# First maxima over the last four chunks, and an up routing whose weights stay in place

**Profiler page.** One profiled execution on the slowest core, in us unless ns is written; L12 is line 12 of the kernel. 1 busy time (PEld: TensorE's weight loads), 2 busy tenths in 40 slices (PEclk: granted clock), 3 DMA queues, 4 the chain that ended last, 5 costly groups with the idle time before them and its releaser, 6 DMA issues. The chain is left out here.

```text
span 2709.3 us, 53308 instructions
## 1 busy us (share of the span) xinstructions
PE 2508.7 (93%) x22674; PEld 1582.9 (58%) x22674; DVE 1753.1 (65%) x2931; ACT 1343.2 (50%) x2196; POOL 333.3 (12%) x191
## 2 busy tenths in 40 slices
PE   6999999999998989999999999988979798888887
PEld 4522222222222655555579999977445687878785
DVE  1878888888881654323359999983779344545455
ACT  3477777777777651111136666653222243434343
POOL 4300000000000031000000000000204434242420
PEclk8999999999999989999999999989989699999998
DMA  6542313232201100000000000010011223232320
GB/s 174 146 59 25 48 25 45 28 40 32 25 1 30 49 32 0 1 1 0 1 1 1 1 1 1 1 37 1 0 55 73 91 66 100 77 100 80 96 81 18
DMA packets 84963, 111.19 MB, mean 41 GB/s; under 512 B 19060, under 2 KB 67831, under 8 KB 82167
## 3 DMA queue, kind: packets, MB, share of 16 engines
q1 hardware_dynamic: 84726, 107.79, 16.8%
HBM read 82.19 MB, written 25.17 MB: 40 GB/s over the span
## 5 line engine op out<-in xcount | busy, mean ns | idle before, releaser
L418 DVE TENSOR_REDUCE top<-scores 128x1 f32<-128x1024 f32 x512 | 602.7, 1218 | 120.4 <-PE scores L254 120.2
L401 ACT ACTIVATE XT<-front 128x512 f32<-128x512 f32 x1024 | 552.8, 600 | 155.2 <-PE front L265 142.6
L254 PE MATMUL scores<-ks,qs 96*128 96x512 bf16 x1024 | 342.8, 382 | 17.5 <-DMA ks<-k_parts 12.6
L265 PE MATMUL front<-qs,ks 99*128 99x512 bf16 x1024 | 347.8, 384 | 10.5 <-DMA qs<-top_rows 6.0
L265 PEld LDWEIGHTS front<-qs,ks 99*128 99x128 bf16 x1024 | 97.6, 97 | 326.7 <-ACT XT L401 238.1
L1050 ACT ACTIVATE early<-early,shift 128x1024 f32<-128x1024 f32 x128 | 147.1, 1149 | 142.4 <-DVE early L1064 142.0
L935 DVE SCALAR_TENSOR_TENSOR early<-pu,bu,sg 128x512 f32<-128x512 f32 x64 | 48.0, 751 | 258.9 <-PE pu L862 258.9
L918 ACT ACTIVATE sg<-pg,bg 128x512 f32<-128x512 f32 x64 | 44.0, 687 | 309.1 <-PE pg L862 309.1
L1153 PE MATMUL pgt<-ident,spare 128*128 128x128 f32 x1536 | 186.6, 279 | 6.7 <-DVE spare L1082 5.0
L1153 PEld LDWEIGHTS pgt<-ident,spare 128*128 128x128 f32 x1536 | 180.6, 193 | 14.1 <-DVE spare L1093 7.2
L254 PEld LDWEIGHTS scores<-ks,qs 96*128 96x128 bf16 x1024 | 100.2, 98 | 113.5 <-DMA ks<-k_parts 13.0
(11 more groups left out here) (320 smaller groups left out, 4179.1 us busy)
## 6 DMA issues: line engine op xcount, KB each, us to landing
qs<-q_parts SPq DMA_DIRECT2D x96, 128.0 KB, 5.7
ks<-k_parts SPq DMA_DIRECT2D x96, 128.0 KB, 6.2
expert_slot<-in_b_up SPq DMA_DIRECT2D x4, 2048.0 KB, 8.2
expert_slot<-in_a_up SPq DMA_DIRECT2D x4, 2048.0 KB, 10.5
hot_d<-kept_xt SPq DMA_DIRECT2D x128, 64.0 KB, 2.1
expert_slot<-in_route_down SPq DMA_DIRECT2D x4, 2048.0 KB, 11.4
q_parts<-spare SPq DMA_DIRECT2D x16, 384.0 KB, 2.9
k_parts<-spare SPq DMA_DIRECT2D x16, 384.0 KB, 3.0
```

What stands on the lines that cost most here:

```text
L254: mm = pe.matmul(scores[:, slot, half * CH:(half + 1) * CH], qs[0:STACK, u % SLOTS, h, q * P:(q + 1) * P], ks[0:STACK, u % SLOTS, h, half ...
L265: pe.matmul(scores_t[:, n % BANKS, :], ks[0:ROWS, u % SLOTS, h, kb * P:(kb + 1) * P], qs[0:ROWS, u % SLOTS, h, qh * CH:(qh + 1) * CH], sta ...
L401: act.activation(probs[:, t % DEPTH, h, :], scores_t[:, n % BANKS, :], ACT.Exp, scale=float(HD) ** -0.5).then_inc(probs_ready, 1)
L418: dve.tensor_reduce(top[:, n % TOPS:n % TOPS + 1], scores[:, slot, :], AX.X, ALU.max).then_inc(job_read, 1)
```

**Old kernel.**

| | us |
|---|---|
| median of 3 runs | 2714.09 (2709.71 to 2716.16) |
| the profiled execution | 2711.37 |
| its span | 2709.3 |
| PE busy | 2508.7 (93%) |
| VectorE busy | 1753.1 (65%) |
| ScalarE busy | 1343.2 (50%) |
| GpSimd busy | 333.3 (12%) |
| granted TensorE clock, mean | 0.967 |

**Reference program.**

```python
# layer 0, first block: 16 heads of width 16, W_* of shape (16, 256, 16)
Q, K, V = (einsum('bsd,hdk->hbsk', x, W) for W in (W_query, W_key, W_val))
attn = softmax(einsum('hbqk,hbnk->hbqn', Q, K) / 4)
x = layernorm(x + einsum('hbqv,hve->bqe', einsum('hbqn,hbnv->hbqv', attn, V), W_out))
...
# layer 1, last block: pairs of tokens' rows, 64 experts, top 2
def kmoe(x_flat, W_router, A, B, scale, bias, d_in1, d_in2, d_out1, d_out2, top_k):
    logits = x_flat @ W_router.T                     # (tokens, 64)
    vals, idx = top_k(logits, 2); probs = softmax(vals)
    Y = einsum('nkoi,nij,nkpj->nkop', A[idx], x_flat.reshape(-1, d_in1, d_in2), B[idx])
    return einsum('nkop,nk->nop', Y, probs) * scale + bias
h = gelu(kmoe(x.reshape(-1, 1024), W_up, A_up, B_up, ...))    # 1024 tokens of 32 x 32
x = layernorm(x + kmoe(h, W_down, A_down, B_down, ...))
```

**Change tried.** In the projections the 40 first tops are taken over chunks 4 to 7, 2 or 3 to a step, instead of over chunks 3 to 7; unit 1 is loaded one piece to a step instead of two, unit 2 after the projections; the first unit's negated maxima are sent after step 30 instead of step 29 (steps count from 0). In the Kronecker stage the router's weights become the stationary side: 16 matmuls of 512 columns in two column halves, one copy to SBUF and four turns, in place of 64 matmuls of 64 columns. The picks of blocks 0 and 1 come first, those of the other six after the first one-hot rows. The odd parts of the first chunk's tokens have a room of their own.

```diff
--- before.py
+++ after.py
@@ -103,7 +103,8 @@
     TOP = 4
     PER = 2 * DT
     FIRST = 2 * PER + 1
-    EARLY = NC - LEAD // (2 * PER)
+    EARLY = NC // 2
+    TAKE = (NC - EARLY) * PER
     ROW = H0 * (HD + 1)
     FAR = QT + N // ROW
     with ExitStack() as ctx:
@@ -146,6 +147,10 @@
         o_out = m.sem("o_out")
         block = ctx.enter_context(nc.Block())
 
+        def early_tops(n):
+            n -= EARLY * PER
+            return range(LEAD * n // TAKE, LEAD * (n + 1) // TAKE) if n >= 0 else ()
+
         def tops_of(t):
 
             first = LEAD + t * PER_STEP
@@ -199,12 +204,11 @@
                     if FIRST <= n < FIRST + 4:
                         load(0, range((n - FIRST) * 3, (n - FIRST + 1) * 3))
                     if FIRST + 4 <= n < FIRST + 16:
-                        for j in range((n - FIRST - 4) * 2, (n - FIRST - 3) * 2):
-                            load(1 + j // 12, [j % 12])
-                    if n == NC * PER - 3:
+                        load(1, [n - FIRST - 4])
+                    if n == NC * PER - 2:
                         send_top(0)
             wait_kept(NC)
-            for u in range(3, SLOTS - 1):
+            for u in range(2, SLOTS - 1):
                 load(u)
             for u in range(UNITS):
                 if u + SLOTS - 1 < UNITS:
@@ -317,12 +321,10 @@
                         turn(c + 1, o // 2)
                     project(c, o)
                     project_values(c, o)
-                    if c >= EARLY:
-                        for n in range(2):
-                            top = (c - EARLY) * 2 * PER + o * 2 + n
-                            slot = job_bank()
-                            top_half(top, slot, 0)
-                            top_half(top, slot, 1)
+                    for early in early_tops(c * PER + o):
+                        slot = job_bank()
+                        top_half(early, slot, 0)
+                        top_half(early, slot, 1)
             pe.wait_ge(ones_ready, SLOTS)
             pe.wait_ge(rest_ready, NC * PER)
             pe.wait_ge(v_copied, NC * DEPTH)
@@ -442,9 +444,8 @@
                         dve.wait_ge(low_ready, n - DEPTH + 1)
                     dve.tensor_tensor(rest[:, n % DEPTH, :], pp[:, n % DEPTH, :], parts[:, n % DEPTH, 0, :],
                                       ALU.subtract).then_inc(rest_ready, 1)
-                    if c >= EARLY:
-                        for half in range(2):
-                            take_top((c - EARLY) * 2 * PER + o * 2 + half)
+                    for early in early_tops(n):
+                        take_top(early)
             for t in range(TOTAL):
                 for n in tops_of(t):
                     take_top(n)
@@ -1918,6 +1919,7 @@
         zc = m.sb("zc", [P, TILES, D])
         tb = m.sb("tb_s", [P, BUFS, 2, T.CLASSES, K2, 2, W1])
         y = m.sb("y_s", [P, 2, W1, W1])
+        up_raw = y[:, 0, :, :].rearrange("p t n -> p (t n)")[:, 0:CH]
         best_u = m.sb("best_u", [P, BLOCKS, 8])
         place_u = m.sb("place_u", [P, BLOCKS, 8], U32)
         idx_u = m.sb("idx_u", [P, BLOCKS, K2])
@@ -1934,6 +1936,11 @@
         hot_d = m.sb("hot_d", [P, 2, 2, K2, 2, E])
         xs = hot_d[:, :, :, :, :, :].rearrange("p v r k u e -> p (v r k u e)").rearrange("p (q t n) -> p q t n", q=2, t=4)
         ohd = m.sb("ohd", [P, 2, 2, K2, P])
+        xs_more = ohd[:, :, :, :, :].rearrange("p v r k n -> p (v r k n)").rearrange("p (q t n) -> p q t n", q=2, t=4)
+
+        def part_room(c, part):
+            return xs_more if c == 0 and part % 2 else xs
+
         stats = m.sb("stats_s", [P, TILES, 6])
         total = m.sb("total_s", [P, TILES])
         diff = m.sb("diff_s", [P, TILES])
@@ -1947,12 +1954,14 @@
         pr = m.ps("pr_s", [P, 2, CH])
 
         gathered, kept_act, kept_dve = m.sem("gathered_k"), m.sem("kept_act_k"), m.sem("kept_dve_k")
+        xs_more_landed = m.sem("xs_more_landed_k")
         xs_landed, own_ready, xb_made, h_kept = m.sem("xs_landed_k"), m.sem("own_ready_k"), m.sem("xb_made_k"), m.sem("h_kept_k")
         slot_landed = [m.sem("slot0_landed_k"), m.sem("slot1_landed_k")]
         s1_ready, mid_act, mid_dve, s2_ready, biased, h_ready = (m.sem("s1_ready_k"), m.sem("mid_act_k"), m.sem("mid_dve_k"), m.sem("s2_ready_k"),
                                                          m.sem("biased_k"), m.sem("h_ready_k"))
         up_logits, hot_u_ready, hot_u_turned, ohu_ready = (m.sem("up_logits_k"), m.sem("hot_u_ready_k"),
                                                            m.sem("hot_u_turned_k"), m.sem("ohu_ready_k"))
+        up_kept, up_turned = m.sem("up_kept_k"), m.sem("up_turned_k")
         gap_ready, gate_ready = m.sem("gap_ready_k"), m.sem("gate_ready_k")
         logits_ready, logits_kept, logits_turned = m.sem("logits_ready_k"), m.sem("logits_kept_k"), m.sem("logits_turned_k")
         hot_d_ready, hot_d_turned = m.sem("hot_d_ready_k"), m.sem("hot_d_turned_k")
@@ -1970,17 +1979,21 @@
         @block.sync
         def _(sp):
             def tokens_in(c, part):
-                if part:
+                if c == 0:
+                    if part >= 2:
+                        sp.wait_ge(xb_made, (part - 1) * K2)
+                elif part:
                     sp.wait_ge(xb_made, (c * PARTS + part) * K2)
-                elif c:
+                else:
                     sp.wait_ge(hot_d_turned, 2 * c)
                 for g in range(4):
                     r2 = g // K2
                     rows = slice(c * T.ROWS + r2 * PAIRS, c * T.ROWS + (r2 + 1) * PAIRS)
                     for q in range(2):
                         q4 = part % 2 * 2 + q
-                        sp.dma_start(xs[g * W1:(g + 1) * W1, q, :, :],
-                                     kept_xt[q4 * W1:(q4 + 1) * W1, part // 2, :, rows]).then_inc(xs_landed, 16)
+                        sp.dma_start(part_room(c, part)[g * W1:(g + 1) * W1, q, :, :],
+                                     kept_xt[q4 * W1:(q4 + 1) * W1, part // 2, :, rows]
+                                     ).then_inc(xs_more_landed if c == 0 and part % 2 else xs_landed, 16)
 
             def residual_in(c):
                 for t4 in range(4):
@@ -2020,13 +2033,18 @@
         def _(pool):
             def spread(c):
                 for part in range(PARTS):
-                    pool.wait_ge(xs_landed, 16 * 8 * (c * PARTS + part + 1))
+                    if c == 0 and part % 2:
+                        pool.wait_ge(xs_more_landed, 16 * 8 * (part // 2 + 1))
+                    elif c == 0:
+                        pool.wait_ge(xs_landed, 16 * 8 * (part // 2 + 1))
+                    else:
+                        pool.wait_ge(xs_landed, 16 * 8 * (c * PARTS + part - 1))
                     for k in range(K2):
                         n = (c * PARTS + part) * K2 + k
                         if n:
                             pool.wait_ge(xb_made, n)
                         pool.tensor_scalar(xb[:, :, k * W1 + part * 8:k * W1 + part * 8 + 8],
-                                           xs[:, :, :, :].rearrange("p q t n -> p n (q t)"), own[:, k:k + 1], None,
+                                           part_room(c, part).rearrange("p q t n -> p n (q t)"), own[:, k:k + 1], None,
                                            ALU.mult).then_inc(xb_made, 1)
 
             def keep_hidden(c):
@@ -2058,12 +2076,16 @@
         def _(pe):
             def route_up():
                 pe.wait_ge(landed, 16 * LOADS)
-                for b in range(BLOCKS):
-                    for k in range(4 * DT):
-                        mm = pe.matmul(pr[:, 0, b * E:(b + 1) * E],
-                                       XT[:, k % DT, k // DT, b * P:(b + 1) * P], ru[:, k, :],
+                for k in range(4 * DT):
+                    for half in range(2):
+                        mm = pe.matmul(pr[half * E:(half + 1) * E, 0, :], ru[:, k, :],
+                                       XT[:, k % DT, k // DT, half * CH:(half + 1) * CH],
                                        start=(k == 0), stop=(k == 4 * DT - 1))
                 mm.then_inc(up_logits, 1)
+                pe.wait_ge(up_kept, 1)
+                for n in range(PER_BANK):
+                    mm = pe.transpose(pr[:, 0, n * P:(n + 1) * P], up_raw[:, n * P:(n + 1) * P], ident[:, :])
+                mm.then_inc(up_turned, 1)
 
             def turn_hot_u(c):
                 pe.wait_ge(hot_u_ready, c + 1)
@@ -2278,7 +2300,7 @@
                 if c + 1 < CHUNKS:
                     keep_hot_u(c + 1)
                 act.activation(warm[:, :], eps[:, :], ACT.Sigmoid)
-                act.wait_ge(gap_ready, c + 2)
+                act.wait_ge(gap_ready, c + 3)
                 act.activation(gate_d[:, :, :], gap_d[:, :, :], ACT.Sigmoid).then_inc(gate_ready, 1)
                 act.wait_ge(hot_d_turned, 2 * c + 2)
                 act.copy(ohd[:, 0, :, :, :].rearrange("p r k n -> p (r k n)"), pr[:, 0, :]).then_inc(ohd_plain, 1)
@@ -2298,10 +2320,12 @@
```

(37 more changed lines are left out.)

**Predicted.** PE was taken as the engine that everything waits for at both places. From 2714 us, 6 us for the projections and 16 us for the Kronecker stage were subtracted, giving 2692 us, range 2680 to 2704.

**After the run.** Faster: a run takes 0.5% less time than it did.

| | before | after |
|---|---|---|
| median, us | 2712.18 (2709.71 to 2716.16, 6 runs) | 2699.35 (2693.64 to 2702.67, 6 runs) |
| ratio | | 0.995, 95% interval 0.9937 to 0.9963 |
| the profiled execution, us | 2711.37 | 2693.64 |
| its span, us | 2709.3 | 2691.8 |
| granted clock, mean | 0.967 | 0.973 |

The change takes 12.8 us off, where 22 were forecast; the time lies in the upper part of the forecast range (2680 to 2704, likeliest 2692).

The account below looks back on a forecast made before the run.

Parts of the forecast that it names:

- The router's weights made stationary: Kronecker routing: 32 passes of 512 columns replace 128 weight-bound passes, 27.56 us down to 12, 15 us saved.
- The copy and turns paid for by the picks that leave the chain: Kronecker routing: added copy and four turns, about 2 us, are paid by six blocks' picks leaving the chain.
- The gather at the higher clock: Kronecker gather, 30.84 us: would take 26.7 at a measured rate; 1 us or more back if the clock rises sooner.
- The second room lets the spreading finish in time: Kronecker stage: the second room lets the spreading finish before the earlier gather ends; no size given.
- The attention part: Projections: load wait 12.6 us falls to about 5, clock gives 2, later maxima cost 4; about 6 us saved.
- just what PE needs: Projections: at 2.5 maxima per step VectorE needs 0.69 + 2.5 x 1.22 = 3.7 us, the same as PE.
- The strongest way to a slower kernel: Routing at low clock without overlap (27 plus 3 us), later maxima cost 4, load wait moves: about 2721 us; slower 0.03.

Follow-up runs that it names:

- Kronecker part alone: The kernel before with only the change's whole Kronecker stage, the projections left as before: 2697.88 us, ratio 0.9942.
- attention part alone: The kernel before with only the change's projections (first tops, loads, sending of maxima), the Kronecker stage left as before: 2716.36 us, ratio 1.0013.

**Why the kernel got faster, and by less than forecast.**

The main cause of the measured outcome: the Kronecker stage starts its products about 16 us earlier after its own start (50.4 us instead of 66.1), because its router's logits take 9.94 us instead of 27.56; and a part of that is given back by the projections, which end 3.4 us later. With the Kronecker part alone the kernel took 2697.9 us against 2711.7, 13.8 us less; with the attention part alone 2716.4 us, 4.7 us more. The two add up to a gain of 9 us, less than the 12.8 us measured for both, by no more than the intervals (about 0.13% of the time either way) allow.

The forecast total held, but not for its reasons in full. It counted on 16 us from the Kronecker stage and 6 us from the projections. The first came nearly as forecast, with an unforeseen loss inside it; the second came with the opposite sign. The range of 12 us either way covered that. Part of it was luck: the kernel before was measured at 2712.2 us, 1.9 us below the 2714.1 that the forecast started from.

**The router's weights made stationary: right.** The prediction took 27.56 us down to 12 us, by passes that cost half where the two column halves overlap, from a start at the low clock. The trace has 9.94 us. It began at a granted clock of 0.50 (1.2 GHz), with a pair of passes every 0.85 us, and went on at 1.00 (2.4 GHz), with a pair every 0.43 us, from about 2134 us, 6 us after its start. The 128 passes of before, whose weight loads filled the time (PEld busy 5.00 of 5 us), stayed at 0.50 for all of their 27.6 us with PE busy throughout. Ahead of both, PE was mostly idle at 0.50 (busy 0.8 of 3.3 us before, 1.6 of 4.1 us after). Most of the gain isn't the clock's: 16 pairs at 0.85 us would be 13.6 us, an estimate from these figures, which leaves 14 us to the new form and about 4 to the clock. The Trainium skill, "TensorEngine Tiling (Array Packing)", section "When to Use Tiling", names just this move for a streamed side of 64 columns, a swap of the two sides together with two column tiles; here the trace agrees, with 9.94 against 27.56 us.

**The copy and turns paid for by the picks that leave the chain: wrong, 3.3 us.** By the prediction the stretch from the logits' end to the first gather matmul stayed as long as it was, 6.8 us; it took 10.1 us. The copy (0.70 us) and the turns (0.67 us) were about as expected; but idx_u, the picked indices, took 1.72 us, where the same kind of operation took 0.17 us before, and hot_u operations, the one-hot rows, took 0.9 to 2.0 us four times, where they took 0.25 to 0.32. With GpSimd's spreading held back until these were done the stretch took 6.3 us. So these operations, which had fallen into a pause of GpSimd before (2151.95 to 2157.34 us), now meet its spreading and are slowed by it. The Trainium skill, "SBUF — State Buffer", section "SBUF: two separate sides", describes a port pair that VectorE and GpSimd share as a lock which the loser waits out in full. The trace agrees that the two collide, but not on the waiting: other hot_u operations ran in 0.25 to 0.31 us in the middle of a 3.7 us GpSimd instruction, and the longest delay was 1.7 us.

**The gather at the higher clock: about 1 us, as forecast.** It took 29.54 us instead of 30.84 in the two profiled executions. That isn't there each time: in the one profiled execution with the third score tile moved it took 31.15 us.

**The second room lets the spreading finish in time: right, and the prediction gave it no price of its own.** With one room left, the change took 2707.5 us, 8.2 us more, and the products waited 9.1 us for the spread tokens. The faster router alone would have met this wait.

**The attention part: wrong in sign.** The prediction had 6 us saved: 12.6 us of wait for the load, of which 5 us would stay, 2 us back from the clock, and 4 us lost to maxima sent later. Up to the first projection of chunk 4 it was better than that: this came at 61.5 us instead of 76.7, 15.3 us sooner. The wait of 12.6 us went whole; eight score tiles (3.4 us) had not been done yet; the passes after the wait had lost about 2.7 us at the low clock. Of the 5 us that were to stay only new waits of 1.7 us for ScalarE and 0.5 us for VectorE came, with ScalarE held up by the sends; and this execution had been 0.9 us behind before that wait. The failing step is the next, that VectorE needs 3.7 us a step, "just what PE needs". That is an average over steps; the steps hold two tiles and three in turn. With two banks, the third must wait for the first reduction of 1.22 us, and PE, in order, does nothing else. It lost 8.7 us in nine waits for VectorE, nearly all of it at the third tile of the eight steps with three. The last 16 steps took 16.5 us longer than before: 3.4 us for the eight tiles, 8.7 us for these waits, 0.8 us for one more wait for ScalarE, some 1.7 us for a stretch of ten microseconds at a mean clock of 0.83. The rest, about 1.9 us, is for the most part what a stop costs beside its wait: in a pair of steps that grew by 1.50 us the tile is 0.43 and the wait 0.89, which leaves 0.18 us, and nine stops make 1.6 us by this estimate. The wait for the maxima's rows rose by 2.1 us, where 4 us had been charged. So the first key matmul came 3.4 us later instead of 6 us sooner.

That the cause is the order and not VectorE's load was shown by an edit of the order: with each third tile issued behind the next projection the waits for VectorE in the first 200 us fell from 9.0 to 2.0 us, and the first key matmul came 7.1 us sooner. With the maxima also sent one step sooner it came 11.4 us sooner, and the kernel took 2690.2 us, 9.2 us under the change.

**The strongest way to a slower kernel** (the routing at the low clock without overlap, and the load's wait only moved) held in one half: waits for VectorE, the eight tiles and the later maxima did use up what the load's wait had cost, but the routing neither stayed at the low clock nor lacked the overlap.

What stays open: the total with the third tile moved alone was only 2.3 us under the change although the attention began 7.1 us sooner and the Kronecker stage 6.5 us sooner. From the start of that stage to the end its profiled execution needed 578 us against 564 us in that of the change, with PE's mean granted clock there at 0.92 against 0.95. The code of that stage is the same in both, so executions differ in how long it runs at the low clock; what decides that wasn't tried. The time of a single execution therefore can't settle a few microseconds.

**What to carry to other kernels.**

Balance between two engines has to be read step by step, against the number of buffers between them: two banks carry two tiles at once, and a third in a row makes the producer wait however well the averages match; put other work of the producer between them. When a wait is shortened, look for the next one behind it (here the spreading of the tokens, 9.1 us) and remove both, or the gain stops there. And count a small VectorE operation that is moved beside a busy GpSimd at what it cost here, up to 2 us and not 0.2.

**What the runs showed of the hardware that was not expected.**

- 128 fp32 passes of 64 columns, each with a weight load of 128 columns, kept PE busy for 27.6 us without a break and the granted clock stayed at 0.50 for all of it; 32 passes of 512 columns with the clock at 0.50 at the start saw it at 1.00 for the last 4 to 5 of their 9 to 10 us.
- VectorE's small SBUF operations beside a GpSimd tensor_scalar of 3.7 us were slow at two places of it, not throughout. Those that started in its first 0.7 us ended 2.0 us after its start (in the change: idx_u of 1.72 us, hot_u of 2.00 us). Those that started 2.6 to 3.0 us after its start ended within 0.1 us of its end (hot_u of 1.18, 0.99 and 0.86 us). Between the two, hot_u operations took their usual 0.25 to 0.31 us. The kernel with one room and the one with the Kronecker part alone show the same two places; a tensor_tensor was slow at the first of them only (1.37 us with the spreading held back, 1.90 us with the Kronecker part alone) and not at the second (0.17 us).
- Executions of one kernel differed by 6 to 14 us out of 2700 (2693.64 to 2702.67 for the change, 2709.29 to 2723.25 with the attention part alone). In the change the slower ones have the lower mean granted clock, 0.971 against 0.973.
